# A fused two-layer LoRA mixture kernel: x's identity is added in PSUM by VectorE, ScalarE's queue issues the first half of W, and TensorE runs 20 warm-up products

## The chip, the cores and the metric

One core of one Trainium2 chip runs the kernel. The metric is the device time of one execution in microseconds (us), as a median over executions of the same program. TensorE has a granted clock with two levels, 1.2 and 2.4 GHz.

## The reference, cut to what matters

x has 8 x 128 = 1024 tokens of 512 features. A first layer (cond) and a second layer (ffn) are applied, and the result is added to x:

```
base1 = x W^T ;  logits1 = x Wr^T + 5 * onehot(language) ; gates1 = softmax over the top 2 of 8
y     = base1 + 2 * sum_e gates1[e] * (x A1[e]^T) B1[e]^T
base2 = y W_base^T + b_base ; g = softmax(y W_gate^T) - sigmoid(y W_thr^T + b_thr)/8 ; g = max(g,0)/sum
out   = x + base2 + 2 * sum_e g[e] * (y A2[e]^T) B2[e]^T
```

The first layer's dense part is linear, so the kernel never forms y. It forms F = W^T M2T once, where M2T holds the second layer's 138 narrow columns (128 of A2, 8 of the gate, 1 of the threshold and a pad) and the 512 columns of W_base, and then multiplies x by F. The residual "x +" is the identity matrix added to the 512 wide columns of F.

## The kernel before, in words

Precision: every fp32 matrix is split in two fp32r halves, `_hi` (a copy that rounds) and `_lo` (the difference), and a product is three passes: hi x hi, hi x lo, lo x hi. For F, ScalarE makes M2T_hi, and VectorE makes W_hi, W_lo and M2T_lo (`minus`, L572). For x, ScalarE makes xT_hi and VectorE xT_lo.

Stages, in the order of TensorE's queue (`block.tensor`):

1. Warm-up: 10 products of a 128x128 bf16 constant, into bank 0, whose results are overwritten (L400).
2. `f_identity` (L412), eight products of a bf16 identity with a shifted window of `shifted_ident`: they open the accumulation of F's eight PSUM tiles and leave the identity there. F has 4 row blocks k, each in two parts: part 0 is columns 0 to 240 (banks 0 to 3), part 1 is columns 240 to 650, 410 wide (banks 4 to 7). `shifted_ident` is zeroed by VectorE (L580), and GpSimd writes the diagonal (L241).
3. `f_pass` (L405), 96 products, one row block q = 0..3 of W and M2T after another, 24 for each: 12 of 240 columns, 12 of 410. For q = 0 the loads are cut, W by halves (`W_HALF`) and M2T by parts, and part 0 is formed first: for each half of W two hi-hi passes, two with M2T_lo, two with W_lo; then part 1. The last passes, at q = 3, each raise f_mm, first for the four tiles of part 0, then for the four of part 1.
4. `x_narrow` for tokens 0 to 3 (tiles of 128 tokens, 12 products each of 274 columns, L390), then G (24 products), `x_narrow` for tiles 4 to 7, then the wide products `out_x`, `y2_group` (L487) and the LoRA products.

F leaves PSUM twice: ScalarE's `f_part` copies a tile into F_hi (L283) after f_mm, and VectorE's `f_low` subtracts that from the tile into F_lo (L572). `x_narrow(0)` needs F's part 0 only, one row block after the other; `out_x` needs all.

Queues around the change. SyncE issues every load in one row: M2T row block 0 part 0 (L205), W row block 0 half 0 and half 1 (L209), M2T part 1 (L205), W and M2T of row blocks 1 to 3 by turns (L212, L213), then x's first chunk, M1T, x's other chunks, B1 and the small ones. ScalarE starts with its table load (L279), then M2T_hi for each q and part, xT_hi chunk 0, M1T's copy, xT_hi chunk 1, the four `f_part(0, k)`, xT_hi chunk 2, then `f_part(1, t)` and `xn_copy(t)` by turns for t = 0 to 3 with xT_hi chunk 3 behind t = 1. VectorE: the memset, W's and M2T's halves, `x_low(0)`, M1T's low half, `x_low(1)`, `f_low(0)`, `x_low(2)`, `x_low(3)`, `f_low(1)`, then the gates of layer 1 for tiles 0 to 3 (a chain of small operations that each wait for the one before), whose result `hg` is transposed in 32x32 squares (L663); ScalarE and GpSimd move the squares into hgT, and `y2_group(0)` needs them.

Of the kernel before, what the change touches and what calls it, by code (L numbers as in the profile page):

```python
# [36 lines left out]
MAX_THRESHOLD = 0.125  # L37
MASKED = -3.0e38
EXP_FINITE = 87.0
WARM_UP = 10  # L40
NARROW_PART = 240


def adaln_ffn_kernel(nc, xT, itok, W, M1T, M2T, B1, B2T, b_base, b_thr, out):
# [16 lines left out]
    CUT = max(NARROW_PART, N2)  # L61
    PART = [(0, CUT), (CUT, N2 + O)]
    W_HALF = [(0, D // 2), (D // 2, D)]
    WIDE = max(b - a for a, b in PART)
    assert ER == P and out.shape[0] == T * P

    out_tiles = out.rearrange("(t p) o -> t p o", p=P)
# [5 lines left out]
    with ctx:  # L73
        def sb(name, shape, dt=F32):
            return ctx.enter_context(nc.sbuf_tensor(name, shape, dt))

        def sem(name):
# [11 lines left out]
        itok_sb = sb("itok_sb", [P, T], I32)  # L89


        shifted_ident = sb("shifted_ident", [P, 2 * WIDE + P], BF16)
        xT_hi = sb("xT_hi", [P, K, T * P], F32R)
        xT_lo = sb("xT_lo", [P, K, T * P], F32R)
        W_hi = sb("W_hi", [P, Q, D], F32R)
# [72 lines left out]
            "gap_set", "hg_sq_set", "y2_set", "shift_set", "hw_sq_set", "out_set", "step_done"))  # L168
        hg_on_act, hg_on_pool, hw_on_act, hw_on_pool = map(sem, ("hg_on_act", "hg_on_pool", "hw_on_act", "hw_on_pool"))

        shifted_zero, shifted_set, iota_set, rank_set, b1_hi, b1_lo, b2_hi, b2_lo = map(sem, (
            "shifted_zero", "shifted_set", "iota_set", "rank_set", "b1_hi", "b1_lo", "b2_hi", "b2_lo"))

        def tok(t):
            return slice(t * P, (t + 1) * P)
# [11 lines left out]
        def turned_square(v, g, a, b):  # L187

            at = v[a * SQ:(a + 1) * SQ, group_tok(g)]
            return at[:, b * P:(b + 1) * P].rearrange("p (i n) -> p i n", i=GROUP)  # L190

        def group_tok(g):
            return slice(g * GROUP * P, (g + 1) * GROUP * P)

# [6 lines left out]
        @block.sync  # L201
        def _(sp):
            def load_m2_part(i):
                a, b = PART[i]
                sp.dma_start(M2T_sb[:, 0, a:b], M2T_rows[0, :, a:b]).then_inc(ld_m2_part[i], 16)  # L205

            load_m2_part(0)
            for h, (a, b) in enumerate(W_HALF):
                sp.dma_start(W_sb[:, 0, a:b], W_rows[0, :, a:b]).then_inc(ld_w_half[h], 16)  # L209
            load_m2_part(1)  # L210
            for q in range(1, Q):
                sp.dma_start(W_sb[:, q, :], W_rows[q]).then_inc(ld_w[q - 1], 16)  # L212
                sp.dma_start(M2T_sb[:, q, :], M2T_rows[q]).then_inc(ld_m2[q - 1], 16)  # L213
            sp.dma_start(xT_sb[:, :, chunk_tok(0)], xT[0]).then_inc(ld_x[0], 16)
            sp.dma_start(M1T_sb[:, :, :], M1T).then_inc(ld_m1, 16)
            for c in range(1, CHUNKS):
                sp.dma_start(xT_sb[:, :, chunk_tok(c)], xT[c]).then_inc(ld_x[c], 16)
            sp.dma_start(B1_sb[:, :, :], B1_rows).then_inc(ld_b1, 16)
            sp.dma_start(itok_sb[:, :], itok.broadcast_to([P, T])).then_inc(ld_itok, 16)
            sp.dma_start(bthr_sb[:, :], b_thr.broadcast_to([P, 1])).then_inc(ld_bthr, 16)  # L220
            sp.dma_start(B2T_sb[:, :], B2T).then_inc(ld_b2, 16)
            sp.dma_start(b_sb[:, :], b_base.broadcast_to([P, O])).then_inc(ld_b, 16)

            with sp.Fori(0, T - 2) as t:
                sp.wait_ge(out_set, t + 1)
                sp.dma_start(out_tiles[bass.ds(t, 1)], out_sb[:, bass.ds(t, 1), :]).then_inc(stored, 16)
            sp.wait_ge(out_set, T - 1)
            sp.dma_start(out_tiles[T - 2], out_sb[:, T - 2, :]).then_inc(stored, 16)
            for h in range(2):
                half = slice(h * HALF, (h + 1) * HALF)  # L230
                sp.wait_ge(out_set, T + h)
                sp.dma_start(out_tiles[T - 1, :, half], out_sb[:, T - 1, half]).then_inc(stored, 16)

            sp.wait_ge(stored, 16 * (T + 1))


        @block.gpsimd
        def _(pool):

            pool.wait_ge(shifted_zero, 1)  # L240
            nc.gpsimd.affine_select(out=shifted_ident[:, WIDE:WIDE + P], in_=shifted_ident[:, WIDE:WIDE + P],  # L241
                                    compare_op=ALU.not_equal, fill=1.0, base=0, pattern=[[-1, P]],
                                    channel_multiplier=1).then_inc(shifted_set, 1)

            nc.gpsimd.iota(expert[:, :, :], pattern=[[0, T], [1, E]], base=0, channel_multiplier=0).then_inc(iota_set, 1)
            pool.wait_ge(iota_set, 1)
            nc.gpsimd.tensor_scalar(rank[:, :, :], expert[:, :, :], -1.0, float(E), ALU.mult, ALU.add).then_inc(rank_set, 1)

            for ld, whole, hi, lo, hi_set, lo_set in (
                    (ld_b1, B1_sb[:, :, :], B1_hi[:, :, :], B1_lo[:, :, :], b1_hi, b1_lo),  # L250
                    (ld_b2, B2T_sb[:, :], B2T_hi[:, :], B2T_lo[:, :], b2_hi, b2_lo)):
                pool.wait_ge(ld, 16)
                nc.gpsimd.tensor_copy(hi, whole).then_inc(hi_set, 1)
                pool.wait_ge(hi_set, 1)
                nc.gpsimd.tensor_tensor(lo, whole, hi.bitcast(F32), ALU.subtract).then_inc(lo_set, 1)

            pool.wait_ge(b2_lo, 1)
            moves = 0
            for g in range(2):
                pool.wait_ge(hg_sq_set, g + 1)  # L260
                for a, b in ON_POOL:
                    if moves > 0:
                        pool.wait_ge(hg_on_pool, moves)
                    nc.gpsimd.tensor_copy(square(hgT, g, a, b), turned_square(hg_sq, g, a, b)).then_inc(hg_on_pool, 1)  # L264
                    moves += 1
            pool.wait_ge(hg_on_pool, moves)
            moves = 0
            for g in range(2):
                pool.wait_ge(hw_sq_set, g + 1)
                for a, b in ON_POOL:  # L270
                    if moves > 0:
                        pool.wait_ge(hw_on_pool, moves)
                    nc.gpsimd.tensor_copy(square(hwT, g, a, b), turned_square(hw_sq, g, a, b)).then_inc(hw_on_pool, 1)  # L273
                    moves += 1


        @block.scalar
        def _(act):
            nc.scalar.preload_act_table(ACT.Exp)  # L279

            def copy(dst, src):
# [19 lines left out]
            def f_part(i, k):  # L301

                a, b = PART[i]
                act.wait_ge(f_mm, i * K + k + 1)
                copy(F_hi[:, k, N1 + a:N1 + b], bank[F_BANK[i][k]][:, 0:b - a]).then_inc(f_hi, 1)

            for k in range(K):
# [78 lines left out]
        def _(pe):  # L386
# [13 lines left out]
                nc.tensor.matmul(bank[0][:, 0:P], ones, ones, start=True, stop=True)  # L400


            def f_pass(q, k, i, W_part, M2T_part, last=False):
                a, b = PART[i]
                return nc.tensor.matmul(bank[F_BANK[i][k]][:, 0:b - a], W_part[:, q, k * P:(k + 1) * P],  # L405
                                        M2T_part[:, q, a:b], start=False, stop=last)

            def f_identity(k, i):

                a, b = PART[i]  # L410
                from_col = WIDE - min(max(N2 + k * P - a, -P), b - a)
                return nc.tensor.matmul(bank[F_BANK[i][k]][:, 0:b - a], shifted_ident[:, WIDE:WIDE + P],  # L412
                                        shifted_ident[:, from_col:from_col + b - a], start=True, stop=False)

            pe.wait_ge(shifted_set, 1)
            for i in range(2):
                for k in range(K):
                    f_identity(k, i)

            for h in range(2):  # L420
                ks = range(h * K // 2, (h + 1) * K // 2)
                pe.wait_ge(m2_hi, 1)
                pe.wait_ge(w_hi, h + 1)
                for k in ks:
                    f_pass(0, k, 0, W_hi, M2T_hi)
                pe.wait_ge(m2_lo, 1)
                for k in ks:
                    f_pass(0, k, 0, W_hi, M2T_lo)
                pe.wait_ge(w_lo, h + 1)
                for k in ks:  # L430
                    f_pass(0, k, 0, W_lo, M2T_hi)
            pe.wait_ge(m2_hi, 2)
            for k in range(K):
                f_pass(0, k, 1, W_hi, M2T_hi)
                f_pass(0, k, 1, W_lo, M2T_hi)
            pe.wait_ge(m2_lo, 2)
            for k in range(K):
# [123 lines left out]
        def _(dve):  # L561
# [15 lines left out]
            def over_rank(v):  # L577
                return v.unsqueeze(3).broadcast_to([P, v.shape[1], E, R])

            nc.vector.memset(shifted_ident[:, :], 0.0).then_inc(shifted_zero, 1)  # L580
            def m2_low(q, i):
                a, b = PART[i]
                dve.wait_ge(m2_hi, 2 * q + i + 1)
# [18 lines left out]
            def x_low(c):  # L602
                dve.wait_ge(x_hi, c + 1)
                minus(xT_lo[:, :, chunk_tok(c)], xT_sb[:, :, chunk_tok(c)], xT_hi[:, :, chunk_tok(c)]).then_inc(x_lo, 1)

            def f_low(i):
                a, b = PART[i]
                for k in range(K):
                    dve.wait_ge(f_hi, i * K + k + 1)
                    minus(F_lo[:, k, N1 + a:N1 + b], bank[F_BANK[i][k]][:, 0:b - a],  # L610
                          F_hi[:, k, N1 + a:N1 + b]).then_inc(f_lo, 1)
# [2 lines left out]
            dve.wait_ge(m1_hi, 1)  # L614
            minus(F_lo[:, :, 0:N1], M1T_sb[:, :, :], F_hi[:, :, 0:N1]).then_inc(m1_lo, 1)
            x_low(1)
            f_low(0)

            for c in range(2, CHUNKS):
                x_low(c)  # L620
            f_low(1)
# [180 lines left out]
```

## Time and profile before

| what | value |
|---|---|
| time, median of 3 runs (lowest, highest) | 75.25 us (74.64, 75.47) |
| the profiled execution's own time | 75.31 us |
| its span | 73.5 us |
| busy: TensorE, VectorE, ScalarE, GpSimd | 70.1, 45.4, 33.3, 10.6 us |

Times in the trace are microseconds from the span's start. Some 1.8 us of the profiled execution's time lie outside the span (75.31 less 73.5). TensorE has two rows of work, PE for the matmuls and PEld for the weight loads. Matmuls are pipelined: a matmul's row shows a duration that reaches over the start of the next, so the cost of one in a stream is the distance between two starts.

### The profile page before, as it was taken

How to read it: one execution, taken by the hardware profiler on the slowest of the kernel's cores; microseconds unless marked ns; L12 is line 12 of the kernel's file. 1: busy time of each engine (PE TensorE's matmuls, PEld its weight loads, DVE VectorE, ACT ScalarE, POOL GpSimd, SP SyncE). 2: the span in 40 equal slices, each digit the busy share in tenths (PEclk: the TensorE clock that was granted, in tenths of full speed). 3: DMA queues.
4: the chain of work that ended last, by engine and by line, in shares of the span. 5: the costliest groups of instructions: out<-in, count | busy, mean ns of one | idle time of the engine just before them, and what ended most of it. 6: DMA issues, size and time to landing. Idle time of an engine off the chain costs nothing.

```text
span 73.5 us, 1207 instructions
## 1 busy us (share of the span) xinstructions
PE 70.1 (95%) x412; PEld 63.2 (86%) x412; DVE 45.4 (62%) x126; ACT 33.3 (45%) x89; POOL 10.6 (14%) x27
## 2 busy tenths in 40 slices
PE   5999999999999999999999999999999999999950
PEld 5599899999999999999888887888888888998840
DVE  2174299985790898893188995896891193303560
ACT  5320445754935720539980199469819920000000
POOL 2200000000798000006000050041016000000000
PEclk9999999999999999999999999999999999999999
DMA  0799999999200000000000000000000025430374
GB/s 7 222 291 271 359 363 393 354 343 319 104 1 0 0 0 0 0 13 0 0 4 0 0 0 0 0 0 0 0 0 0 9 81 204 166 119 0 144 272 155
DMA packets 6101, 7.71 MB, mean 105 GB/s; under 512 B 720, under 2 KB 4048, under 8 KB 6096
## 3 DMA queue, kind: packets, MB, share of 16 engines
q1 hardware_dynamic: 6096, 7.65, 31.5%
q8 instruction: 3, 0.05, 0.3%
q14 instruction: 2, 0.02, 0.1%
HBM read 5.55 MB, written 2.10 MB: 104 GB/s over the span
## 4 chain that ended last, share of the span: by engine, by line
PE 95%; DVE 1%; issue 0%
PE bank L390 67%; PE bank L405 21%; PE bank L412 3%; PE bank L487 3%; PE bank L400 2%; DVE xT_sb L750 1%
## 5 line engine op out<-in xcount | busy, mean ns | idle before, releaser
L390 PE MATMUL bank<-F_hi,xT_hi 128*128 128x274 f32 (+2 forms) x68 | 22.7, 334 | 0.0
L390 PE MATMUL bank<-F_hi,xT_lo 128*128 128x274 f32 (+2 forms) x68 | 22.6, 332 | 0.0
L390 PE MATMUL bank<-F_lo,xT_hi 128*128 128x274 f32 (+2 forms) x68 | 22.5, 331 | 0.0
L390 PEld LDWEIGHTS bank<-F_hi,xT_lo 128*128 128x128 f32 x68 | 12.8, 189 | 1.3
L390 PEld LDWEIGHTS bank<-F_lo,xT_hi 128*128 128x128 f32 x68 | 12.8, 189 | 1.1
L390 PEld LDWEIGHTS bank<-F_hi,xT_hi 128*128 128x128 f32 x68 | 12.8, 188 | 1.1
L724 DVE TENSOR_TENSOR xT_sb<-bank,b_sb 128x512 f32<-128x512 f32 x7 | 4.8, 690 | 9.2 <-PE bank L390 9.2
L405 PE MATMUL bank<-M2T_hi,W_lo 128*128 128x240 f32 (+1 forms) x32 | 9.4, 320 | 0.0
L405 PE MATMUL bank<-M2T_lo,W_hi 128*128 128x240 f32 (+1 forms) x32 | 9.0, 328 | 0.0
L283 ACT COPY hgT<-W_sb 32x128 f32<-32x128 f32 x24 | 7.1, 297 | 4.0 <-DVE W_sb L663 3.5
L283 ACT COPY M2T_sb<-W_sb 32x128 f32<-32x128 f32 x24 | 7.1, 297 | 3.8 <-DVE W_sb L663 3.3
L572 DVE TENSOR_TENSOR xT_lo<-xT_sb,xT_hi 128x1024 fp32r<-128x1024 f32 x4 | 5.8, 1455 | 3.2 <-ACT xT_hi L283 3.1
L405 PE MATMUL bank<-M2T_hi,W_hi 128*128 128x240 f32 (+1 forms) x32 | 7.1, 339 | 0.0
L283 ACT CAST M2T_hi<-M2T_sb 128x240 fp32r<-128x240 f32 (+1 forms) x8 | 3.4, 463 | 6.6 <-DMA M2T_sb<-in_M2T_dram 6.6
L405 PEld LDWEIGHTS bank<-M2T_lo,W_hi 128*128 128x128 f32 x32 | 6.4, 207 | 0.0
L405 PEld LDWEIGHTS bank<-M2T_hi,W_lo 128*128 128x128 f32 x32 | 6.2, 199 | 0.0
L405 PEld LDWEIGHTS bank<-M2T_hi,W_hi 128*128 128x128 f32 x32 | 5.4, 205 | 0.5 <-issue 0.5
L572 DVE TENSOR_TENSOR M2T_lo<-M2T_sb,M2T_hi 128x240 fp32r<-128x240 f32 (+1 forms) x8 | 3.9, 492 | 2.7 <-ACT M2T_hi L283 2.7
L283 ACT COPY xn<-bank 128x274 f32<-128x274 f32 x8 | 3.1, 391 | 4.3 <-PE bank L390 4.3
L264 POOL COPY hgT<-W_sb 32x128 f32<-32x128 f32 x8 | 2.3, 289 | 17.4 <-DVE W_sb L663 17.0
L283 ACT CAST xT_hi<-xT_sb 128x1024 fp32r<-128x1024 f32 x4 | 4.2, 1060 | 1.3 <-DMA xT_sb<-in_xT_dram 1.3
L273 POOL COPY M2T_sb<-W_sb 32x128 f32<-32x128 f32 x8 | 2.7, 337 | 10.4 <-DVE W_sb L663 10.1
(93 smaller groups left out, 100.6 us busy)
## 6 DMA issues: line engine op xcount, KB each, us to landing
xT_sb<-in_xT_dram SPq DMA_DIRECT2D x4, 512.0 KB, 8.0
out_dram<-xT_sb SPq DMA_DIRECT2D x7, 256.0 KB, 2.0
M2T_sb<-in_M2T_dram SPq DMA_DIRECT2D x3, 325.0 KB, 5.7
W_sb<-in_W_dram SPq DMA_DIRECT2D x3, 256.0 KB, 5.3
M1T_sb<-in_M1T_dram SPq DMA_DIRECT2D x1, 272.0 KB, 7.0
W_sb<-in_W_dram SPq DMA_DIRECT2D x2, 128.0 KB, 2.2
B_sb<-in_B_dram SPq DMA_DIRECT2D x1, 256.0 KB, 8.9
B2T_sb<-in_B2T_dram SPq DMA_DIRECT2D x1, 256.0 KB, 5.3
```

The lines of the kernel that those rows point to most:

```text
L264: nc.gpsimd.tensor_copy(square(hgT, g, a, b), turned_square(hg_sq, g, a, b)).then_inc(hg_on_pool, 1)
L273: nc.gpsimd.tensor_copy(square(hwT, g, a, b), turned_square(hw_sq, g, a, b)).then_inc(hw_on_pool, 1)
L283: return nc.scalar.copy(dst, src)
L390: mm = nc.tensor.matmul(dst, lhsT, rhs, start=first and n == 0, stop=last and n == len(terms) - 1)
L400: nc.tensor.matmul(bank[0][:, 0:P], ones, ones, start=True, stop=True)
L405: return nc.tensor.matmul(bank[F_BANK[i][k]][:, 0:b - a], W_part[:, q, k * P:(k + 1) * P], M2T_part[:, q, a:b], start=False, stop=last)
L412: return nc.tensor.matmul(bank[F_BANK[i][k]][:, 0:b - a], shifted_ident[:, WIDE:WIDE + P], shifted_ident[:, from_col:from_col + b - a], st ...
L487: last = nc.tensor.matmul(bank[Y2_BANK[j % 2]][:, i * N2:(i + 1) * N2], hgT[:, tok(PAIR * j + i)], G_narrow[:, :], start=True, stop=True)
L572: return nc.vector.tensor_tensor(lo, whole, hi.bitcast(F32), ALU.subtract)
L724: nc.vector.tensor_tensor(out_sb[:, t, :], bank[OUT_BANK[t]][:, :], b_sb[:, :], ALU.add).then_inc(out_set, 1)
L750: nc.vector.tensor_tensor(out_sb[:, T - 1, half], bank[HALF_BANK[h]][:, 0:HALF], b_sb[:, half], ALU.add).then_inc(out_set, 1)
```

## The change

It has three parts.

- The identity: `shifted_ident` (bf16, 128 x 948), its memset by VectorE and the eight products `f_identity` go. The first hi-hi pass of each F tile opens the accumulation (`first=True`). GpSimd makes a plain 128x128 fp32 identity. When the last pass of an F tile has raised f_mm, VectorE adds the identity's columns that fall into that tile, in place in PSUM (`add_identity`), and raises f_eye; ScalarE's `f_part` waits for f_eye where the tile has such columns. These are part 0 of k = 0 (102 columns) and part 1 of k = 0 to 3 (26, 128, 128 and 128 columns): five additions.
- The load: W's row block 0 half 0 is issued by ScalarE as its first instruction, ahead of its table load; SyncE issues the rest in the order it had.
- The warm-up: 20 products in place of 10.

```diff
-WARM_UP = 10
+WARM_UP = 20
@@ block.sync
             load_m2_part(0)
-            for h, (a, b) in enumerate(W_HALF):
-                sp.dma_start(W_sb[:, 0, a:b], W_rows[0, :, a:b]).then_inc(ld_w_half[h], 16)
+            a, b = W_HALF[1]
+            sp.dma_start(W_sb[:, 0, a:b], W_rows[0, :, a:b]).then_inc(ld_w_half[1], 16)
             load_m2_part(1)
@@ block.gpsimd
-            pool.wait_ge(shifted_zero, 1)
-            nc.gpsimd.affine_select(out=shifted_ident[:, WIDE:WIDE + P], ...
+            nc.gpsimd.memset(ident[:, :], 0.0).then_inc(ident_zero, 1)
+            pool.wait_ge(ident_zero, 1)
+            nc.gpsimd.affine_select(out=ident[:, :], in_=ident[:, :], compare_op=ALU.not_equal, fill=1.0,
+                                    base=0, pattern=[[-1, P]], channel_multiplier=1).then_inc(ident_set, 1)
@@ block.scalar
+            a, b = W_HALF[0]
+            act.dma_start(W_sb[:, 0, a:b], W_rows[0, :, a:b]).then_inc(ld_w_half[0], 16)
             nc.scalar.preload_act_table(ACT.Exp)
@@ f_part(i, k)
                 act.wait_ge(f_mm, i * K + k + 1)
+                if has_eye(i, k):
+                    act.wait_ge(f_eye, EYES.index((i, k)) + 1)
@@ block.tensor
-            pe.wait_ge(shifted_set, 1)
-            for i in range(2):
-                for k in range(K):
-                    f_identity(k, i)
...
-                    f_pass(0, k, 0, W_hi, M2T_hi)
+                    f_pass(0, k, 0, W_hi, M2T_hi, first=True)
@@ block.vector
-            nc.vector.memset(shifted_ident[:, :], 0.0).then_inc(shifted_zero, 1)
...
+            def add_identity(i, k):
+                a, b = eye_cols(i, k)
+                at = PART[i][0]
+                first = N2 + k * P
+                dve.wait_ge(f_mm, i * K + k + 1)
+                nc.vector.tensor_tensor(bank[F_BANK[i][k]][:, a - at:b - at], bank[F_BANK[i][k]][:, a - at:b - at],
+                                        ident[:, a - first:b - first], ALU.add).then_inc(f_eye, 1)
...
             x_low(1)
+            dve.wait_ge(ident_set, 1)
+            for k in range(K):
+                if has_eye(0, k):
+                    add_identity(0, k)
             f_low(0)
-
+            for k in range(K):
+                if has_eye(1, k):
+                    add_identity(1, k)
             for c in range(2, CHUNKS):
                 x_low(c)
             f_low(1)
```

## Rows read from the trace of the kernel before

**Rows 1.** The page, part 1: busy us, share of the span and instructions of each engine.
```profile
PE 70.1 (95%) x412; PEld 63.2 (86%) x412; DVE 45.4 (62%) x126; ACT 33.3 (45%) x89; POOL 10.6 (14%) x27
```
**Rows 2.** The chain that ended last, in order of time: start us, us, what.
```profile
0.78 1.23 PE bank L400 x10
2.01 2.31 PE bank L412 x8
4.31 15.47 PE bank L405 x96
...
38.39 0.94 PE bank L487 x8
```
**Rows 3.** Timeline, the opening: start us, us, engine line op out<-in [idle before <-releaser].
```profile
0.74 1.28 ACT L279 ACT_TABLE_LOAD   x1 [0.74 <-PEq L791]
0.74 0.39 SPq L205 DMA_DIRECT2D M2T_sb<-in_M2T_dram  x1
...
1.19 0.89 SPq L209 DMA_DIRECT2D W_sb<-in_W_dram  x2
...
2.85 0.39 ACT L283 CAST M2T_hi<-M2T_sb 128x240 fp32r<-128x240 f32 x1 [0.83 <-DMA M2T_sb<-in_M2T_dram]
3.07 0.43 SPq L213 DMA_DIRECT2D M2T_sb<-in_M2T_dram  x1
...
3.42 0.29 DVE L588 CAST W_hi<-W_sb 128x256 fp32r<-128x256 f32 x1 [2.05 <-DMA W_sb<-in_W_dram]
3.63 0.40 DVE L572 TENSOR_TENSOR M2T_lo<-M2T_sb,M2T_hi 128x240 fp32r<-128x240 f32 x1
```
**Rows 4.** Timeline of PE alone, in short stretches from 4.3 to 11.0.
```profile
4.31 0.41 PE L405 MATMUL bank<-M2T_hi,W_hi 128*128 128x240 f32 x1
...
6.18 0.27 PE L405 MATMUL bank<-M2T_hi,W_lo 128*128 128x240 f32 x1
...
10.06 0.27 PE L405 MATMUL bank<-M2T_lo,W_hi 128*128 128x240 f32 x1
...
10.97 0.35 PE L405 MATMUL bank<-M2T_lo,W_hi 128*128 128x410 f32 x1
```
**Rows 5.** Timeline where TensorE passes from row block 0 to row block 1.
```profile
7.90 0.94 PE L405 MATMUL bank<-M2T_lo,W_hi 128*128 128x410 f32 x4
...
8.24 0.83 ACT L283 CAST M2T_hi<-M2T_sb 128x240 fp32r<-128x240 f32 x2 [2.91 <-DMA M2T_sb<-in_M2T_dram]
...
8.78 1.44 PE L405 MATMUL bank<-M2T_hi,W_hi 128*128 128x240 f32 x8
```
**Rows 6.** DMA issues: count, KB each, median us from issue to landing.
```profile
W_sb<-in_W_dram SPq DMA_DIRECT2D x2, 128.0 KB, 2.2
...
M2T_sb<-in_M2T_dram SPq DMA_DIRECT2D x1, 120.0 KB, 2.1
```
**Rows 7.** Windows: busy us of each engine, PEclk, DMA share, GB/s.
```profile
2.80:3.20 0.40, 0.40 (x3) 0.21 (x2) 0.00 (x0) 0.35 (x1) 0.00 (x0) 1.00 0.79 254
```
**Rows 8.** VectorE's groups, shapes apart: busy us, mean ns of one.
```profile
L572 DVE TENSOR_TENSOR F_lo<-bank,F_hi 128x240 fp32r<-128x240 f32 x4 | 1.4, 402 | 0.8 <-ACT F_hi L283 0.8
...
L572 DVE TENSOR_TENSOR G_lo<-bank,G_hi 128x102 fp32r<-128x102 f32 x1 | 0.2, 227 | 0.0
```
**Rows 9.** Timeline from F's end to the gates and the first hgT.
```profile
17.64 1.15 ACT L283 CAST F_hi<-bank 128x240 fp32r<-128x240 f32 x4 [1.63 <-PE bank L405]
...
18.03 1.35 DVE L572 TENSOR_TENSOR F_lo<-bank,F_hi 128x240 fp32r<-128x240 f32 x4 [0.76 <-ACT F_hi L283]
...
19.76 2.14 DVE L572 TENSOR_TENSOR xT_lo<-xT_sb,xT_hi 128x1024 fp32r<-128x1024 f32 x1 [0.38 <-ACT xT_hi L283]
...
20.77 0.29 PE L390 MATMUL bank<-F_hi,xT_hi 128*128 128x274 f32 x1
...
24.25 1.23 DVE L572 TENSOR_TENSOR xT_lo<-xT_sb,xT_hi 128x1024 fp32r<-128x1024 f32 x1 [2.34 <-ACT xT_hi L283]
...
36.54 1.26 ACT L283 COPY hgT<-W_sb 32x128 f32<-32x128 f32 x4
```

More of the change, by code:

```diff
@@ L63, in adaln_ffn_kernel @@
     W_HALF = [(0, D // 2), (D // 2, D)]
-    WIDE = max(b - a for a, b in PART)
     assert ER == P and out.shape[0] == T * P
@@ L89, in adaln_ffn_kernel @@
         itok_sb = sb("itok_sb", [P, T], I32)
-        shifted_ident = sb("shifted_ident", [P, 2 * WIDE + P], BF16)
+        ident = sb("ident", [P, P])
         xT_hi = sb("xT_hi", [P, K, T * P], F32R)
@@ L169, in adaln_ffn_kernel @@
         hg_on_act, hg_on_pool, hw_on_act, hw_on_pool = map(sem, ("hg_on_act", "hg_on_pool", "hw_on_act", "hw_on_pool"))
-        shifted_zero, shifted_set, iota_set, rank_set, b1_hi, b1_lo, b2_hi, b2_lo = map(sem, (
-            "shifted_zero", "shifted_set", "iota_set", "rank_set", "b1_hi", "b1_lo", "b2_hi", "b2_lo"))
+        ident_zero, ident_set, f_eye, iota_set, rank_set, b1_hi, b1_lo, b2_hi, b2_lo = map(sem, (
+            "ident_zero", "ident_set", "f_eye", "iota_set", "rank_set", "b1_hi", "b1_lo", "b2_hi", "b2_lo"))
         def tok(t):
@@ L190, in turned_square, with eye_cols, has_eye @@
             return at[:, b * P:(b + 1) * P].rearrange("p (i n) -> p i n", i=GROUP)
+        def eye_cols(i, k):
+            return max(PART[i][0], N2 + k * P), min(PART[i][1], N2 + (k + 1) * P)
+        def has_eye(i, k):
+            a, b = eye_cols(i, k)
+            return a < b
+        EYES = [(i, k) for i in range(2) for k in range(K) if has_eye(i, k)]
         def group_tok(g):
@@ L238, in _ @@
         def _(pool):
-            pool.wait_ge(shifted_zero, 1)
-            nc.gpsimd.affine_select(out=shifted_ident[:, WIDE:WIDE + P], in_=shifted_ident[:, WIDE:WIDE + P],
-                                    compare_op=ALU.not_equal, fill=1.0, base=0, pattern=[[-1, P]],
-                                    channel_multiplier=1).then_inc(shifted_set, 1)
+            nc.gpsimd.memset(ident[:, :], 0.0).then_inc(ident_zero, 1)
+            pool.wait_ge(ident_zero, 1)
+            nc.gpsimd.affine_select(out=ident[:, :], in_=ident[:, :], compare_op=ALU.not_equal, fill=1.0,
+                                    base=0, pattern=[[-1, P]], channel_multiplier=1).then_inc(ident_set, 1)
             nc.gpsimd.iota(expert[:, :, :], pattern=[[0, T], [1, E]], base=0, channel_multiplier=0).then_inc(iota_set, 1)
@@ L400, in _, with f_pass @@
                 nc.tensor.matmul(bank[0][:, 0:P], ones, ones, start=True, stop=True)
-            def f_pass(q, k, i, W_part, M2T_part, last=False):
+            def f_pass(q, k, i, W_part, M2T_part, first=False, last=False):
                 a, b = PART[i]
                 return nc.tensor.matmul(bank[F_BANK[i][k]][:, 0:b - a], W_part[:, q, k * P:(k + 1) * P],
[L406 to L413, printed above, removed]
-            pe.wait_ge(shifted_set, 1)
-            for i in range(2):
-                for k in range(K):
-                    f_identity(k, i)
+                                        M2T_part[:, q, a:b], start=first, stop=last)
             for h in range(2):
@@ L433, in _ @@
             for k in range(K):
-                f_pass(0, k, 1, W_hi, M2T_hi)
+                f_pass(0, k, 1, W_hi, M2T_hi, first=True)
                 f_pass(0, k, 1, W_lo, M2T_hi)
@@ L604, in x_low @@
                 minus(xT_lo[:, :, chunk_tok(c)], xT_sb[:, :, chunk_tok(c)], xT_hi[:, :, chunk_tok(c)]).then_inc(x_lo, 1)
+            def add_identity(i, k):
+                a, b = eye_cols(i, k)
+                at = PART[i][0]
[3 more added lines that the diff above has]
+                                        ident[:, a - first:b - first], ALU.add).then_inc(f_eye, 1)
             def f_low(i):
```

## The prediction

> **What bounds the kernel now.** I read the page's busy times first: TensorE works for 95% of the span, no other engine for more than 62% [rows 1]. Then the chain that ended last: from 0.78 on it is TensorE's own instructions without a break, first the 10 warm-up products, then the eight identity products for 2.31 us, then the 96 passes of F, and so on [rows 2]. So an edit can pay in two ways only: less work of TensorE, or an earlier start of work that nothing else then holds back. Which of the opening's rows is work that has to be done? The timeline of the opening says what the passes of F need: M2T_hi, cast from 2.85 to 3.24, and W_hi, cast from 3.42 to 3.71 [rows 3]. The stream of passes has its second start at 4.31, and there the distance between starts is about 0.21 us, so the first began at 4.10 [rows 4]. That is 0.39 us after W_hi: the identities, which run from 2.01 until then [rows 2], hold F back by that much, no more. They stand mostly in the shadow of the loads.
>
> The same rows hold a second thing. A 240-column pass costs 0.21 us up to 6.1 (from 4.31 to 6.18 in 9 steps), and 0.114 us later (8 steps from 10.06 to 10.97) [rows 4]. The first is the rate of the 1.2 GHz level, the second that of 2.4 GHz, though the windows' clock column shows 1.00 in the low stretch too [rows 7]. TensorE worked with hardly a pause from 0.78 until the rise at 6.1.
>
> The third is the handover from row block 0 to 1. Four 410-column passes start from 7.90 on, 0.20 apart (0.94 less the last one's own 0.35, over three steps), so the next pass could start at 8.68; it starts at 8.78. ScalarE cast M2T's block 1 as soon as it had landed, 8.24, and the first of its two casts of 0.83 together was done near 8.65 [rows 5]. So a wait of 0.10 us for a transfer lies here, hidden behind a busy row, and it matters more than its size: it is the post that an earlier start runs into.
>
> **The change part by part.** Sums are made against the profiled execution, 75.31 us (span 73.5 and 1.8 around it); the median of the runs is 75.25, 0.06 less.
>
> *The identities go, W's first half is issued by ScalarE.* Before, SyncE issued M2T's part at 0.74 and W's half at 1.19 [rows 3]; they landed 2.1 and 2.2 us later [rows 6], at 2.85 and 3.4. Now both go at about 0.74, and everything behind them on SyncE goes one issue, 0.45 us (1.19 less 0.74), sooner: W's half 1, M2T's part 1, blocks 1 to 3, and x. Alone, both would have landed by 2.95; but they share the engines, which carried 254 GB/s at a share of 0.79 around 3 us [rows 7], so 120 KB more beside one costs up to 0.5 us. I take the middle, 3.1 for both. Then W_hi is done at 3.1 + 0.29 = 3.4, M2T_hi at 3.1 + 0.39 = 3.5, and the first pass starts at 3.55, 0.55 earlier than 4.10. Bounds: 3.3 (both as fast as alone) to 3.9 (both by 0.5 slower).
>
> Does VectorE keep up then? M2T_lo takes 0.40 behind M2T_hi [rows 3], so 3.9; the third pass wants it at 3.97. Then W_lo (0.42 for this size, about 4.25) is wanted at 4.4. No new stall over 0.1.
>
> ScalarE's table load moves behind its DMA issue (0.39 to 0.45 by SyncE's rows), so it ends near 2.45 instead of 2.02 [rows 3]. The cast waits for data until 3.1 and hides it. Before, the cast began 0.83 after the load's end, and its wait ended with the DMA; were all 0.83 a cost of the load, the cast would start at 3.28 and the first pass at 3.7. That is 0.15 worse, in the lower half of the gain. The Trainium skill (ScalarE: Activation LUTs, What ACT_TABLE_LOAD costs) has a rule that speaks against this edit: the load takes about 1283 ns and then about 1380 ns of drain. By it the cast could not start before 3.8. The trace has the 1.28, but a cast 0.83 after its end, so the drain is not in force in that length here.
>
> *What an earlier start is worth.* Until 6.1 TensorE works at the low level: 0.55 us is 2.6 passes more by then, and each would have cost 0.114 us at the high one: 0.30 us. That is the first discount. The second is the post at block 1: TensorE now asks at 8.68 - 0.30 = 8.38. M2T's block 1 was issued at 3.07 and landed at 8.24 [rows 3, 5]. If it lands 0.45 earlier, the cast is done at 8.2 and the first pass can start at 8.33. So the gain is 0.30 + 0.10 = 0.40 by TensorE, and at most the shift of the landing, 0.45. The landing may shift by less, since the engines are busy by then, from nothing to 0.45; I take that it shifts by 0.40 or more, as its issue does. Gain 0.40 us.
>
> *The warm-up.* 10 products took 1.23 us [rows 2], so 20 end at about 3.2 at the latest, before the data. They cost nothing on the path and leave TensorE idle for 0.3 to 0.6 us. Without a stretch like this in the trace I take it as harmless to the clock; the other case is a rival below.
>
> *The five additions.* No row shows an addition back into PSUM. The nearest are a subtraction out of PSUM, 227 ns at 102 columns and 402 at 240 [rows 8]; I take 0.23 for 102 columns and 0.2 to 0.26 for the others, 1.2 us in all; bounds 0.8 (none over 0.16) to 2.0 (all like 240 columns). The first is on the way f_mm, addition, F_hi, F_lo, x_narrow(0). ScalarE starts F_hi at 17.64, VectorE's F_lo for the four tiles ends at 19.38, and the last row block is wanted at 20.77, less some 0.2 for its weights [rows 9]. Margin 1.2; one addition and a semaphore take 0.35. The other four stand between `f_low(0)` and `x_low(2)`. They wait for the last f_mm near 19.7, so `x_low(2)` starts 0.4 to 1.0 later. Behind it VectorE idled 2.34 us before `x_low(3)` at 24.25, which waits for ScalarE [rows 9]; that takes all of it, even 2.0. ScalarE's queue: `f_part(1, 0)` waits for two additions, but the `xn_copy(0)` behind it waits for TensorE anyway. If the cover failed, the price would reach hgT: ScalarE's last move ends at 37.80, and TensorE takes it at 38.39 [rows 2, 9], so a delay in VectorE's chain costs time from about 0.4 us. That chain starts at `x_low(3)`, behind `xn_copy(1)`, so it moves earlier with TensorE. Cost nothing. GpSimd's memset and diagonal are wanted at 17.6 and sit at the start.
>
> Sum: 75.31 - 0.40 = 74.91; on the scale of the median, 74.85.
>
> **The rivals.**
>
> *A. The pause delays the clock's rise (slower).* Before, the rise came 5.3 us after the first product (0.78 to 6.1) with no long pause. If the idle stretch ahead of 3.55 makes it start again, the rise comes at 8.85. By then the old kernel had done 2.0/2 + 2.75 - 0.10 = 3.65 us of work counted at the high level, the new one 5.3/2 = 2.65. It loses 1.0 us: 76.25. It decides only if a pause of 0.3 to 0.6 counts; for it speaks that the edit takes out gapless products, against it that TensorE works for most of every stretch. Chance 0.12.
>
> *B. The transfers don't come earlier.* The engines are full from 3.2 on, and M2T's block 1 lands at 8.24 whatever is issued 0.45 sooner. Then TensorE waits there longer, and the whole gain is given back: 75.25. For it: the landing took 5.2 us, where the first took 2.1. Against it: shares below 0.8 up to 3.2 leave room that an earlier issue fills. Chance 0.15.
>
> *C. More is gained.* Both first transfers land as if alone, start 3.3, and the clock rises so early that the 0.8 us is worth all of itself, with the landing moved by more than its issue: 0.8 + 0.1 = 0.9, 74.35. The spread of the runs before, 0.83 us, says that something in the opening moves from run to run. Chance 0.13.
>
> *D. The table load decides.* Its tail holds M2T_hi until after W, start at 4.2 or so: 0.1 late at the low level costs 0.05, the wait of 0.10 covers it: 75.2. Chance 0.05. The rule of the Trainium skill named above would be this case.
>
> The forecast has 0.55.
>
> **How the numbers follow.** About 1%, 0.75 us, is what a measurement of this kernel can tell from no change. Faster than 74.5 is C and the lower edge of the forecast: 0.13 + 0.09 = 0.22. Slower than 76.0 is A, and little besides: 0.13. The rest, 0.65, is within 1%. The range is 74.3 to 75.8: the forecast's own bounds (gain 0 to 0.6, with 0.2 of scatter), B and D, and C's edge; A is left out.
>
> **What would show it right or wrong.** The passes of F should start at 3.5 to 3.6, the step between starts still 0.21 until about 6.1 and 0.11 after. M2T_hi's cast for block 1 should start at 7.8 to 7.9, not 8.24, and the first pass of block 1 at about 8.38. If the cast hasn't moved, B is right; if the step stays 0.21 beyond 7, A. ScalarE's first cast near 3.1; if it starts at 3.3 or later with data there, D. VectorE's four additions at 18.7 to 20.0, `x_low(3)` again 0.4 earlier than 24.25 with idle time before it, and no idle time of PE's weight loads from 9 us on. The forecast is wrong altogether if TensorE has a pause at 19.2, where F passes into `x_narrow`.

## The result, and the profile after

The changed kernel takes 76.31 us (median of 6 runs, 75.46 to 76.78), the kernel before 75.09 beside it (6 runs, 74.64 to 75.47). The ratio is 1.0148 with a 95% interval of 1.0108 to 1.0189: slower by 1.1 us. Ratios and intervals, here and below, are worked out without the executions that took over 1.5% more than the fastest of the same kernel, and are not quite the quotient of the medians. Later comparisons gave 75.28, 75.30 and 75.33 for the kernel before (25, 31 and 25 executions), and 76.64 for the changed one (four executions, ratio 1.0191, interval 1.0144 to 1.0238). The forecast was 74.85 with a range to 75.8, so both its sign and its range missed. The profiled execution took 76.23 us with a span of 74.4, 0.92 more than that of before.

The chain that ended last, in order of time, is the first view to read, since it answers to [rows 2]:

```profile
0.74 2.84 DMA W_sb<-in_W_dram
...
4.05 16.65 PE bank L418 x96
20.70 18.61 PE bank L403 x132
39.31 0.94 PE bank L488 x8
```

From F's end on nothing has changed: the next piece is 18.61 us long, as it was, and each later one starts 0.92 later. All of the loss lies before 20.70. The start of F's passes has hardly moved: the third pass starts at 4.60, where it was at 4.53. The 94 passes from there on take longer, 16.10 us (4.60 to 20.70) against 15.25 (4.53 to 19.78). There is as much work in them as before. The new timeline of the opening says what has changed around them (answers to [rows 3, 5]):

```profile
0.74 0.40 ACTq L289 DMA_DIRECT2D W_sb<-in_W_dram  x1
...
0.78 2.29 PE L413 MATMUL bank<-const-bfloat16-1.0 128*128 128x128 bf16 x20 [0.78 <-PEq L806]
...
3.41 0.39 ACT L294 CAST M2T_hi<-M2T_sb 128x240 fp32r<-128x240 f32 x1 [0.96 <-DMA M2T_sb<-in_M2T_dram]
...
3.61 0.29 DVE L588 CAST W_hi<-W_sb 128x256 fp32r<-128x256 f32 x1 [3.61 <-DMA W_sb<-in_W_dram]
...
4.05 0.75 PE L418 MATMUL bank<-M2T_hi,W_hi 128*128 128x240 f32 x2 [0.97 <-DVE W_hi L588]
...
4.60 0.63 PE L418 MATMUL bank<-M2T_lo,W_hi 128*128 128x240 f32 x2
...
7.09 0.55 PE L418 MATMUL bank<-M2T_hi,W_lo 128*128 128x410 f32 x1
7.43 0.55 PE L418 MATMUL bank<-M2T_hi,W_hi 128*128 128x410 f32 x1
...
7.86 0.83 ACT L294 CAST M2T_hi<-M2T_sb 128x240 fp32r<-128x240 f32 x2 [2.10 <-DMA M2T_sb<-in_M2T_dram]
8.12 0.47 PE L418 MATMUL bank<-M2T_hi,W_hi 128*128 128x410 f32 x1
8.42 0.35 PE L418 MATMUL bank<-M2T_hi,W_lo 128*128 128x410 f32 x1
8.60 0.35 PE L418 MATMUL bank<-M2T_hi,W_hi 128*128 128x410 f32 x1
```

Beside it, the third and the 18th pass of the kernel before:

```profile
4.53 0.63 PE L405 MATMUL bank<-M2T_lo,W_hi 128*128 128x240 f32 x2
...
7.34 0.35 PE L405 MATMUL bank<-M2T_hi,W_lo 128*128 128x410 f32 x1
```

Three things are to be seen. First, both loads issued at 0.74 land late, at 3.41 and 3.61 by the casts that waited for them, against 2.85 and 3.42 [rows 3]. Second, the warm-up ends at 3.07 and TensorE then idles for 0.97 us (the bracket at 4.05); before, the identities were there. Third, 410-column passes are still 0.34 us apart from 7.1 to 8.1, the rate of the 1.2 GHz level, and 0.18 apart from 8.4 on; the step between, from 8.12 to 8.42, is 0.30. So the rise to the 2.4 GHz level comes at about 8.4, where it came at 6.1 before [rows 4]. Pass by pass the loss can be counted. The third pass starts some 0.08 us later than before, the 18th 1.08 us later (8.42 against 7.34): the longer stretch at the low level costs 1.0 us. At block 1, where the kernel before waited and this one does not, 0.19 is given back, and 0.89 is left; at F's end it is the 0.92.

Why did the two loads not land sooner? In the windows (busy of each engine, PEclk, DMA share, GB/s) the engines are now full where they had room before [rows 7]:

```profile
2.00:2.40 0.40, 0.40 (x7) 0.40 (x5) 0.00 (x0) 0.40 (x1) 0.00 (x0) 1.00 0.63 148
2.40:2.80 0.40, 0.40 (x7) 0.40 (x4) 0.00 (x0) 0.05 (x1) 0.00 (x0) 1.00 1.05 364
2.80:3.20 0.40, 0.28 (x3) 0.01 (x1) 0.00 (x0) 0.00 (x0) 0.00 (x0) 1.00 1.01 347
```

By 3.2 they had moved some 0.37 MB (0.4 us each at 55, 148, 364 and 347 GB/s). The two first transfers are 0.25 MB. So at least a third of what moved was of W's second half and of what is behind it, issued 0.45 us sooner too, and the data that TensorE waits for shared the engines with it. That this sharing is what made them late is read from the windows; that the issue from ScalarE makes M2T's part late is shown by a run below.

### The profile page after: what moved, and what is told of

Its sections match the earlier page's. It is cut to its first block, busy times and chain, and to the rows that moved or that the text cites. A ratio compares the mean times of both kernels' runs of the same rounds, so it can differ in the third digit from the quotient of the medians.

```text
span 74.4 us, 1222 instructions
## 1 busy us (share of the span) xinstructions
PE 70.0 (94%) x414; PEld 64.1 (86%) x414; DVE 46.2 (62%) x130; ACT 33.3 (45%) x89; POOL 9.9 (13%) x28
## 2 busy tenths in 40 slices
DMA packets 6101, 7.71 MB, mean 104 GB/s; under 512 B 720, under 2 KB 4048, under 8 KB 6096
## 4 chain that ended last, share of the span: by engine, by line
PE 91%; DMA 4%; DVE 1%; issue 0%
PE bank L403 66%; PE bank L418 22%; DMA W_sb<-in_W_dram 4%; PE bank L488 3%; DVE xT_sb L765 1%; DVE W_hi L588 0%
## 5 line engine op out<-in xcount | busy, mean ns | idle before, releaser
L418 PE MATMUL bank<-M2T_hi,W_lo 128*128 128x240 f32 (+1 forms) x32 | 10.1, 342 | 0.0
L418 PEld LDWEIGHTS bank<-M2T_hi,W_lo 128*128 128x128 f32 x32 | 6.8, 220 | 0.0
L294 ACT CAST F_hi<-bank 128x240 fp32r<-128x240 f32 (+1 forms) x8 | 3.2, 447 | 3.2 <-PE bank L418 3.2
```

Of the source, the lines that this page charges most:

```text
L294: return nc.scalar.copy(dst, src)
```

## The experiments

The theory after the result, P: the idle stretch behind the warm-up products delays the clock's rise. Rivals: Q, the missing identity products matter as work, not the gap; R, it is a difference between runs or chips; and ScalarE's issue or VectorE's additions cost the time. All kernels ran in three rounds beside the kernel before, whose median was 75.28 in the first set, 75.30 in the second (on another chip) and 75.33 in the third. The control ran in the third. Each kernel has ten executions, but only four in the control and with 10 products. One execution of each was profiled, so a rise is read from one execution, and a time from all.

**The changed kernel again.**

> The changed kernel itself, as a control beside the others of this set, since the earlier sets ran on other chips. Theory P (the 1 us pause behind the warm-up delays the clock's rise): 0.5 to 1.2 us above the kernel before, so 75.8 to 76.5, and in the profile passes at 0.21 us beyond 6.2. If the first comparison was a matter of the chip: within 0.3 us of the kernel before.

76.64 us, ratio 1.0191 (1.0144 to 1.0238). R falls. In its profile 410-column passes go from a step of 0.34 to one of 0.18 at about 8.3, behind a pause of 1.00 us.

**30 warm-up products.**

```diff
-WARM_UP = 20
+WARM_UP = 30
```

> The changed kernel with 30 warm-up products in place of 20. The extra ten are 1.1 us, so the products end near 4.0 and no idle stretch is left ahead of the first pass of F at 4.05. Theory P (the pause delays the clock's rise): the step between starts falls from 0.21 to 0.11 near 6.1 again instead of 8.1, and the time is about 75.2, that of the kernel before. Theory Q (it is the identity products themselves whose absence delays it, because they are wider work than the warm-up products): the rise stays near 8.1 and the time near 76.2.

75.09 us, ratio 0.9971 (0.9932 to 1.0010). One number in the source takes back the whole loss. The timeline of its profile:

```profile
0.78 3.36 PE L413 MATMUL bank<-const-bfloat16-1.0 128*128 128x128 bf16 x30 [0.78 <-PEq L806]
...
4.07 0.75 PE L418 MATMUL bank<-M2T_hi,W_hi 128*128 128x240 f32 x2
...
5.47 0.63 PE L418 MATMUL bank<-M2T_hi,W_hi 128*128 128x240 f32 x2
5.90 0.54 PE L418 MATMUL bank<-M2T_lo,W_hi 128*128 128x240 f32 x2
6.28 0.38 PE L418 MATMUL bank<-M2T_hi,W_lo 128*128 128x240 f32 x2
6.51 0.35 PE L418 MATMUL bank<-M2T_hi,W_hi 128*128 128x410 f32 x1
```

The passes start at 4.07, as in the changed kernel, but with no bracket of idle time, and the steps of two passes shrink from 0.43 to 0.23 around 6.2. The identity's removal, the additions and ScalarE's issue are all still in this kernel. So none of them costs the time by itself, and Q falls, since the identities are not there.

**10 and 25 warm-up products.** These give the pause other lengths.

```diff
-WARM_UP = 20
+WARM_UP = 10     # and, in the other kernel, 25
```

> The changed kernel with the old 10 warm-up products: they end near 2.0 and the pause ahead of the first pass grows from 1.0 us to 2.0 us. Theory P: the rise comes no earlier than in the changed kernel (8.1), and the time is 76.2 or more. Theory Q: as the changed kernel, 76.2, whatever the number of warm-up products. Rival R (the rise moves from run to run only, and the six runs of each kernel differed by chance): about 75.3 in one round and 76.3 in another.

> The changed kernel with 25 warm-up products: they end near 3.5, so the pause ahead of the first pass at 4.05 is about 0.5 us instead of 1.0. If a shorter pause hurts less, the time lies between 75.1 (no pause) and 76.3 (1.0 us), near 75.5. If any pause at all sets the rise back, it is 76.2 as with 20. If only a pause near 1 us counts, 75.1.

With 10: 76.85 us, 1.0202 (1.0109 to 1.0294), and in the profile a pause of 2.10 us and a rise at 9.3. With 25: 75.22 us, 1.0003 (0.9956 to 1.0049), a pause of 0.45 us, and a rise at about 4.4. First 10 products, then 25:

```profile
4.11 0.75 PE L418 MATMUL bank<-M2T_hi,W_hi 128*128 128x240 f32 x2 [2.10 <-DVE W_hi L588]
...
8.85 0.55 PE L418 MATMUL bank<-M2T_hi,W_hi 128*128 128x410 f32 x1
9.19 0.40 PE L418 MATMUL bank<-M2T_hi,W_lo 128*128 128x410 f32 x1
9.43 0.35 PE L418 MATMUL bank<-M2T_lo,W_hi 128*128 128x410 f32 x1
```

```profile
4.06 0.62 PE L418 MATMUL bank<-M2T_hi,W_hi 128*128 128x240 f32 x2 [0.45 <-DVE W_hi L588]
4.52 0.38 PE L418 MATMUL bank<-M2T_lo,W_hi 128*128 128x240 f32 x2
4.74 0.43 PE L418 MATMUL bank<-M2T_hi,W_lo 128*128 128x240 f32 x2
```

So the pause of half a microsecond costs nothing that can be seen, that of one 1.1 to 1.4 us, that of two 1.5 us; the last two differ by less than their intervals. One of the ten runs with 25 took 76.55, so 0.45 us may be near where it begins to matter; that is not settled. Another kernel below had a pause of 0.42 us in its profile, and none of its ten executions took over 75.34.

**The same 20 products, later.**

```diff
+            pe.wait_ge(rank_set, 1)
             for _ in range(WARM_UP):
```

> The changed kernel with the same 20 warm-up products, but they wait for GpSimd's first small results, so they run from about 2.0 to 4.2, up to the first pass, and the idle time lies ahead of them instead of behind. As much work as in the changed kernel, without a pause in its middle. If it is the pause between the products and the passes that counts, the rise comes earlier than 8.1 and the time is 75.3 to 75.9. If only the amount of work ahead of the passes counts, 76.3 as in the changed kernel.

75.70 us, 1.0054 (1.0007 to 1.0101). The products wait for `rank`, a small result of GpSimd's. They run from 2.04 to 4.1 and the passes follow at 4.11 with no pause; the rise is at 6.4:

```profile
2.04 2.32 PE L414 MATMUL bank<-const-bfloat16-1.0 128*128 128x128 bf16 x20 [2.04 <-POOL rank L256]
4.11 0.76 PE L419 MATMUL bank<-M2T_hi,W_hi 128*128 128x240 f32 x2
...
5.95 0.59 PE L419 MATMUL bank<-M2T_lo,W_hi 128*128 128x240 f32 x2
6.38 0.40 PE L419 MATMUL bank<-M2T_hi,W_lo 128*128 128x240 f32 x2
6.61 0.35 PE L419 MATMUL bank<-M2T_hi,W_hi 128*128 128x410 f32 x1
```

As much work ahead of the passes as in the changed kernel, with the idle time in front of it instead of in its middle, takes back some two thirds of the loss (ratios 1.0191 and 1.0054). That is P against the amount of work. What is left, 0.4 us, fits a later start of the unbroken work, 2.04 instead of 0.78; that reading is argued, not shown.

**W's first half issued by SyncE again, 20 products; then with 27.**

```diff
@@ block.sync
-            a, b = W_HALF[1]
-            sp.dma_start(W_sb[:, 0, a:b], W_rows[0, :, a:b]).then_inc(ld_w_half[1], 16)
+            for h, (a, b) in enumerate(W_HALF):
+                sp.dma_start(W_sb[:, 0, a:b], W_rows[0, :, a:b]).then_inc(ld_w_half[h], 16)
@@ block.scalar
-            a, b = W_HALF[0]
-            act.dma_start(W_sb[:, 0, a:b], W_rows[0, :, a:b]).then_inc(ld_w_half[0], 16)
```

> The changed kernel with W's first half issued by SyncE again, in the order of the kernel before; 20 warm-up products, no identity products. If the two first transfers hold each other up when they are issued together, M2T_hi's cast is back at 2.85 and W_hi's at 3.42, and the first pass starts at 3.75 instead of 4.05, with a pause of 0.7 us behind the warm-up. Theory P leaves open whether 0.7 us is enough to delay the rise: near 76.1 if it is, near 75.1 if not. If ScalarE's issue was harmless the first pass stays at 4.05.

> The changed kernel without ScalarE's issue (SyncE issues W's first half second, as before) and with 27 warm-up products, which end near 3.7 where the first pass could start at 3.75. If the loads issued one after the other land at 2.85 and 3.4, the passes start 0.3 us sooner than with ScalarE's issue and the time is about 74.9. In the run with SyncE's issue and 20 products W landed only at 4.2; if that is usual, it is 75.4 or more, and ScalarE's issue is worth its place.

With 20: 75.73 us, 1.0081 (1.0040 to 1.0122). That is about half the loss of the changed kernel; the interval lies below the control's (from 1.0144) and just meets that of the first comparison (from 1.0108). So with 20 products the issue from ScalarE seems to have a part in the loss, though where TensorE is kept busy until the data comes (30 products, or the identities) it costs nothing that can be seen. P has a reading for it: W's first half can land at 3.44, as in the profile with 27 products, and then the pause is 0.8 us and not 1.0. That is argued; the one profile of this kernel is of its longest execution, with a pause of 1.59 us and a rise at about 10. With 27: 75.34 us, 1.0012 (0.9955 to 1.0068). The expected 74.9 was not reached, though its profile shows the start that was hoped for:

```profile
2.85 0.39 ACT L292 CAST M2T_hi<-M2T_sb 128x240 fp32r<-128x240 f32 x1 [0.83 <-DMA M2T_sb<-in_M2T_dram]
3.44 0.29 DVE L586 CAST W_hi<-W_sb 128x256 fp32r<-128x256 f32 x1 [3.44 <-DMA W_sb<-in_W_dram]
...
3.88 0.75 PE L416 MATMUL bank<-M2T_hi,W_hi 128*128 128x240 f32 x2
```

With SyncE's issue M2T comes 0.55 us sooner than with ScalarE's. W came at 3.44 here, at 4.22 in the profile with 20 products (the longest of that kernel's ten executions), and at 3.80 in that of another below; with ScalarE's issue it came between 3.52 and 3.69 in all ten profiles. So in these profiles the issue from ScalarE delays M2T and does not bring W sooner. W's landing looks steadier with it, but that rests on four profiles against ten, one of them of an execution known to be long.

**ScalarE's issue alone, in the kernel before.** The diff is the one above, the other way round, in the kernel with identities and 10 products.

> The kernel before with one part of the change alone: W's first half issued by ScalarE ahead of its table load. The casts come at 3.4 and 3.6 as in the changed kernel, but the identity products fill TensorE until 4.1, so there is no pause. Theory P: the rise stays near 6.1, and as M2T's block 1 lands 0.4 us earlier (7.86 instead of 8.24) the wait of 0.1 us there goes: 75.0 to 75.2, within 0.2 us of the kernel before. If the issue itself costs the time, near 76.2.

75.17 us, 0.9981 (0.9950 to 1.0013): no cost and no gain. The first casts came at 3.51 and 3.69 against 2.85 and 3.42, so this part of the change alone makes M2T's part late and brings W's half no sooner. The expected landing of M2T's block 1 at 7.86 was missed. Its timeline shows the post at block 1 at work:

```profile
4.69 0.58 PE L407 MATMUL bank<-M2T_lo,W_hi 128*128 128x240 f32 x2
5.11 0.39 PE L407 MATMUL bank<-M2T_hi,W_lo 128*128 128x240 f32 x2
5.33 0.39 PE L407 MATMUL bank<-M2T_hi,W_hi 128*128 128x240 f32 x2
...
8.18 0.83 ACT L285 CAST M2T_hi<-M2T_sb 128x240 fp32r<-128x240 f32 x2 [2.38 <-DMA M2T_sb<-in_M2T_dram]
...
8.72 1.07 PE L407 MATMUL bank<-M2T_hi,W_hi 128*128 128x240 f32 x6 [0.30 <-ACT M2T_hi L285]
```

Here the rise came at about 5.1, 1 us sooner than in the profile of before; why is not known. TensorE reached block 1 early and stood idle (the bracket), and its passes of block 1 start at 8.72, where the kernel before had 8.78. M2T's block 1 was issued 0.47 us sooner than before and cast only 0.06 sooner, so 0.30 us of the early rise is given back there. It need not be: with 25 products the cast came at 7.71, the first pass of block 1 at 8.24, and F ended 0.53 us earlier than before.

**M2T's blocks ahead of W's, with 30 products, and with SyncE's issue and 27.**

```diff
-                sp.dma_start(W_sb[:, q, :], W_rows[q]).then_inc(ld_w[q - 1], 16)
                 sp.dma_start(M2T_sb[:, q, :], M2T_rows[q]).then_inc(ld_m2[q - 1], 16)
+                sp.dma_start(W_sb[:, q, :], W_rows[q]).then_inc(ld_w[q - 1], 16)
```

> The changed kernel with 30 warm-up products, and SyncE issues M2T's block ahead of W's block for blocks 1 to 3, so M2T's block 1 is issued at 2.1 instead of 2.6. The wait at block 1 is for ScalarE's cast of M2T. If that post caps the gain wherever the clock rises early (as with ScalarE's issue alone, where TensorE waited 0.3 us there), this moves the time by 0.1 to 0.3 us against 30 products alone: 74.8 to 75.0. If both blocks land together whatever the order, 75.1.

> SyncE issues W's first half, 27 warm-up products, and M2T's blocks go ahead of W's. In the profile of the kernel with 27 products the passes started at 3.9 and each block of passes behind them waited for M2T (casts at 5.35 and 7.91). M2T's block 1 now lands about 0.5 to 1.0 us sooner and W's later. If the wait at block 1 was what capped it: 75.0 or less. If W's landing takes its place, 75.3 as with 27 alone.

75.21 us (0.9977, 0.9937 to 1.0017) and 75.12 us (0.9962, 0.9931 to 0.9994). The first moved M2T's block 1 from 7.72 to 6.58 and gained nothing that can be measured, against the 0.1 to 0.3 us that were expected; its profile, with a rise near 6.7, had no wait there to remove. The second is the only version whose interval lies below that of the kernel before, by 0.4%, some 0.2 to 0.3 us. It is one of twelve comparisons, and it is not apart from the 30 products alone (0.9932 to 1.0010), so a gain is not shown.

**40 products.**

```diff
-WARM_UP = 20
+WARM_UP = 40
```

> The changed kernel with 40 warm-up products, which end near 5.1 and hold the first pass back by 1.0 us against 30. There is no pause. This measures what a shift of F's start is worth. If the passes up to the rise cost twice their later time, the shift costs 0.5 us where the rise comes after 5.1 and up to 1.0 us where it comes before: 75.6 to 76.1, in the middle 75.8. If the start does not matter because of the wait at block 1, 75.2.

75.26 us, 0.9999 (0.9966 to 1.0033): products that run on for 0.5 us after the data has come cost nothing that can be seen, though 0.5 to 1.0 us were expected. The start moved by 0.5 us only, to 4.55, since the last products ran at the high level already (40 took 3.96 us; they are 0.107 us apart up to 4.0 and 0.059 behind it). The chain in order of time:

```profile
0.78 3.96 PE bank L413 x40
...
19.25 18.61 PE bank L403 x132
37.85 0.53 issue
38.38 1.18 PE bank L488 x8
```

F ends at 19.25, 0.53 earlier than before, and then TensorE waits for just 0.53 us ahead of L488, the products that need hgT. Its VectorE row says why:

```profile
23.71 2.26 DVE L573 TENSOR_TENSOR xT_lo<-xT_sb,xT_hi 128x1024 fp32r<-128x1024 f32 x1 [2.61 <-ACT xT_hi L294]
```

In the kernel before this `x_low(3)` took 1.23 us [rows 9]. GpSimd's subtraction for B2T (23.60, 1.29 us) now runs beside it, in a chain of GpSimd's that first waits for its own load (it landed at 20.07). VectorE's chain to hgT starts there, so it is 0.5 us late and takes back what F had gained. The run with 25 products is the case beside it: F ends at 19.25 too, and the products with hgT follow without a wait.

```profile
19.25 18.61 PE bank L403 x132
37.86 1.02 PE bank L488 x8
```

There GpSimd's subtraction ran from 22.92 to 24.21, and `x_low(3)`, at 23.71 again, took 1.57 us. So an earlier end of F is kept or lost with what VectorE meets. That the two engines hold each other up is read from the overlap; no run took GpSimd's operation away.

**The additions made twice** (x counts twice in the residual), with 30 products.

```diff
+                link(nc.vector.tensor_tensor(bank[F_BANK[i][k]][:, a - at:b - at], bank[F_BANK[i][k]][:, a - at:b - at],
+                                        ident[:, a - first:b - first], ALU.add))
                 nc.vector.tensor_tensor(bank[F_BANK[i][k]][:, a - at:b - at], bank[F_BANK[i][k]][:, a - at:b - at],
```

> 30 warm-up products, and each of VectorE's five additions of the identity is made twice, one after the other (so x counts twice in the residual). It adds 5 instructions of 0.18 to 0.29 us, 1.3 us of VectorE in all. If the additions are hidden as forecast, the time is that of 30 products, 75.1. If they stand on the way to the first narrow product or to the gates, it is longer by what is not covered: 0.3 us for the first addition, up to 1.3 us for all.

75.46 us, 1.0000 (0.9961 to 1.0039), against 0.9971 (0.9932 to 1.0010) for the additions made once: the intervals overlap, so no cost is shown, but the intervals alone would leave room for one of some 0.6 us (my estimate from their widths). The profile does exclude it in that execution. Its one wait of TensorE behind F's start is for M2T's part 1, which landed at 6.10:

```profile
4.40 0.39 PE L418 MATMUL bank<-M2T_lo,W_hi 128*128 128x240 f32 x2
...
6.10 0.54 ACT L294 CAST M2T_hi<-M2T_sb 128x410 fp32r<-128x410 f32 x1 [2.33 <-DMA M2T_sb<-in_M2T_dram]
...
6.69 0.45 PE L418 MATMUL bank<-M2T_hi,W_hi 128*128 128x410 f32 x1 [0.89 <-ACT M2T_hi L294]
6.98 0.35 PE L418 MATMUL bank<-M2T_hi,W_lo 128*128 128x410 f32 x1
7.17 0.35 PE L418 MATMUL bank<-M2T_hi,W_hi 128*128 128x410 f32 x1
...
22.16 3.51 DVE L573 TENSOR_TENSOR xT_lo<-xT_sb,xT_hi 128x1024 fp32r<-128x1024 f32 x2
```

`x_low(2)` and `x_low(3)` are now one piece: the idle time that covered the additions is used up, and not exceeded (TensorE's products with hgT come 18.61 us after F's end, as before).

This profile shows a second thing. The clock had risen by the third pass here, at 4.40: that row's two passes take 0.39 us, where they take 0.63 at the low level. Then TensorE stood idle for 0.89 us, almost as long as in the changed kernel, and the passes behind that pause are 0.19 us apart: the clock did not fall. So, as far as one execution shows, what the changed kernel paid for was not a pause of this length as such but one ahead of the rise.

## Why the prediction was wrong, point by point

- What bounds the kernel, TensorE from 0.78 on: right. That the identities held F back by 0.39 us: too much. The start of 4.10 was reckoned back from the second pass with one step of 0.21, but the first two passes take 0.55 us and not 0.42 (4.05 to 4.60 in the changed kernel). With SyncE's issue, 27 products and W cast at 3.44, nearly the old 3.42, the third pass started at 4.43; with the identities it was 4.53. So they held F back by some 0.1 us, and the 0.55 us of earlier start mixed two scales: by third passes it would have been 0.35 (3.49 for M2T_hi, 0.14 to the first pass, 0.55 to the third, 4.18 against 4.53). Right was the observation that the opening runs at the low level until 6.1.
- "The warm-up. [...] I take it as harmless to the clock": this is the step that failed. I had the pause (0.3 to 0.6 us), had no row for one, and took the harmless case. The identities' worth was not the 2.31 us of work that they are, but that they kept TensorE busy until the data came. Rival A had the mechanism, and the time by luck: 76.25 against 76.31. It put the rise at 8.85, 5.3 us behind a start at 3.55; the profiles of the changed kernel have it at 8.4 and 8.3, some 4.3 us behind a start 0.5 later, and the two errors nearly cancel. I gave it 0.12. In the sum it is a missing term of about +1.0 us.
- "I take the middle, 3.1 for both": mis-sized, and it made the pause longer. The landings were 3.41 and 3.61, at the far end of the stated 0.5 us, and the first pass came at 4.05 instead of 3.55, outside the bounds of 3.3 to 3.9. With the start at 3.55 the pause would have been some 0.5 us, and the run with 25 products shows no cost for one of 0.45. So this error may be what made the pause a costly one: 20 products fit data at 3.1 and not at 3.6. No profile shows 20 products and a pause of 0.5. A cause was in the text: everything behind the two loads is issued sooner too, and it fills the engines beside them. The Trainium skill (DMA: Bandwidth & Descriptors, Issuing engines are not separate DMA queues) has the premise: transfers issued from different engines run on the same 16 DMA engines and interleave, and only issue time is saved. The trace agrees: W's half was issued 0.45 us sooner and cast 0.19 us later, and M2T's part was cast 0.56 us later.
- M2T's block 1: forecast at 7.8 to 7.9, measured 7.86, but 8.14 in the second profile of the same kernel and 8.18 with ScalarE's issue alone. So rival B's premise, a landing that stays at 8.24, was nearly met in two executions. It did not decide the time: the changed kernel's passes reached block 1 at 9.75 and 9.95, long after the cast. The post as a cap: right in kind (0.30 us of idle in the run with ScalarE's issue alone), and it had nothing to cap here.
- "0.30 us for 0.55 us of start": not tested by the change, as the start did not move. With 40 products F started 0.5 us later than with 30 and the median is 0.17 us higher, within the intervals, but there the clock had risen before the start, so it does not test this price.
- The five additions, 1.2 us and hidden: right. They took 0.27, 0.18 and three times 0.29 us (1.3 in all), within the bounds; `x_low(3)` still had 1.48 us of idle time ahead of it. Made twice they still showed no cost.
- Rival D: the cast waited until 3.41, 0.96 us behind the table load, and its wait ended with the DMA. With SyncE's issue it again started 0.83 behind the load's end. The load's tail decided nothing here; one of up to 0.83 us is not excluded.
- Rival C: no run of the changed kernel came near 74.35.

## What to carry to other kernels

Work that "does nothing" at the start may be there to keep TensorE busy: before it is removed, write down when the last filler ends and when the first real product can start, and make the fillers last to the later end. Ten products too many cost nothing that can be seen here (75.09 and 75.26 us), ten too few cost 1.1 to 1.4 us. Issuing a load sooner brings forward all that is queued behind it, and the first data can come later for it. And a gain at the front has to pass each later point that is tied to transfers or another engine (here M2T's block 1, then hgT) before it is a gain in time.

## What the runs showed of the hardware that was not expected

- The clock's rise moves between executions of kernels without a long pause: about 4.1 (40 products), 4.2 (additions twice), 4.4 (25 products), 4.9 (SyncE's issue and 27), 5.1 (ScalarE's issue alone), 6.1 (before, and SyncE's issue with M2T first), 6.2 (30 products) and 6.7 (M2T first), all counted from the span's start, with TensorE's work starting at 0.78 each time. The kernels at 4.2 and 6.2 have the same opening, so one profile cannot tell two kernels apart by it. What sets it within this spread is open. With the pause of about 1 us or more it came outside it each time: 8.4, 8.3, 9.3 and about 10, that is 4.3 to 5.3 us behind the first pass. The granted clock shows 1.00 throughout the opening, so the level is to be read from the distance of the passes' starts (0.21 against 0.11 us for 240 columns).
- M2T's part 1, issued at 1.65 in the kernels with ScalarE's issue, was cast at 5.23 in one profile of the changed kernel and at 6.46 in the other, at 6.10 with the additions made twice, and at 4.80 in the kernel before, where it was issued 0.47 later. At 6.46 and 6.10 TensorE waited for it (0.09 and 0.89 us of idle time).
